# The place on VectorE of a b_lo split and a centring in a recurrent attention kernel

**Profiler page.** One profiled execution on the slowest core, in us unless ns is written; L12 is line 12 of the kernel. 1 busy time (PEld: TensorE's weight loads), 2 busy tenths in 40 slices (PEclk: granted clock), 3 DMA queues, 4 the chain that ended last, 5 costly groups with the idle time before them and its releaser, 6 DMA issues.

```text
span 1454.9 us, 26959 instructions
## 1 busy us (share of the span) xinstructions
PE 1400.7 (96%) x11537; PEld 957.0 (66%) x11537; DVE 806.7 (55%) x1183; ACT 415.3 (29%) x724; POOL 523.8 (36%) x492
## 2 busy tenths in 40 slices
PE   5999999999999999999999999999999999999998
PEld 2677676576765757667676665766667576575765
DVE  7884373736547375482736537365373754727424
ACT  6882222222322122222322322123231222212211
POOL 2522342334324333453334324353252334433331
PEclk9999999999999999999999999999999999999999
DMA  9421111021110301102021110211103011020000
GB/s 366 184 88 59 33 48 48 5 62 35 59 34 5 90 6 59 37 16 77 5 61 35 59 33 5 62 34 59 33 5 90 6 59 37 14 78 5 16 15 30
DMA packets 27769, 74.66 MB, mean 51 GB/s; under 512 B 6913, under 2 KB 10753, under 8 KB 27650
## 3 DMA queue, kind: packets, MB, share of 16 engines
q1 hardware_dynamic: 27360, 72.92, 16.2%
q10 hardware_dynamic: 290, 0.02, 0.0%
HBM read 56.12 MB, written 16.81 MB: 50 GB/s over the span
## 4 chain that ended last, share of the span: by engine, by line
PE 82%; DVE 12%; issue 2%; ACT 2%; DMA 1%; SPq 0%; POOL 0%; DVEq 0%; ACTq 0%; POOLq 0%
PE ring L453 31%; PE ring L569 15%; PE ring L439 13%; PE ring L465 10%; DVE b_lo L830 6%; PE att_ps L532 3%; PE att_ps L528 3%; PE att_ps L488 3%; DVE arena L867 2%; PE att_ps L510 2%; DVE y_odd L790 1%; PE ring L496 1%; DMA raw<-in_ffn_w 1%; ACT junk L1107 1%; DVE arena L902 1%
## 5 line engine op out<-in xcount | busy, mean ns | idle before, releaser
L453 PE MATMUL ring<-b_lo,qkv_q 128*128 128x256 f16 x2048 | 451.2, 273 | 0.0
L453 PE MATMUL ring<-b_hi,qkv_q 128*128 128x256 f16 x2048 | 451.2, 273 | 0.0
L453 PEld LDWEIGHTS ring<-b_hi,qkv_q 128*128 128x128 fp8e4 x2048 | 201.7, 98 | 27.7
L439 PE MATMUL ring<-ffn_q,a_hi 128*128 128x512 fp8e4 x480 | 193.7, 404 | 26.3 <-DVE gate_even L851 18.4
L453 PEld LDWEIGHTS ring<-b_lo,qkv_q 128*128 128x128 fp8e4 x2048 | 200.4, 98 | 27.9
L465 PE MATMUL ring<-qkv_q,b_hi 128*128 128x512 fp8e4 x512 | 194.2, 379 | 0.0
L465 PE MATMUL ring<-qkv_q,b_lo 128*128 128x512 fp8e4 x512 | 194.0, 379 | 0.0
L439 PE MATMUL ring<-ffn_q,a_lo 128*128 128x512 fp8e4 x480 | 192.8, 402 | 0.0
L569 PE MATMUL ring<-proj_q,o_hi 128*128 128x512 fp8e4 x496 | 188.1, 379 | 3.0 <-DVE o_lo L928 3.0
L569 PE MATMUL ring<-proj_q,o_lo 128*128 128x512 fp8e4 x496 | 188.0, 379 | 0.0
L867 DVE TENSOR_TENSOR arena<-att_ps,mask 128x512 f32<-128x512 f32 x128 | 79.5, 683 | 120.3 <-PE att_ps L488 119.9
(11 more groups left out here) (156 smaller groups left out, 1997.6 us busy)
## 6 DMA issues: line engine op xcount, KB each, us to landing
xt<-in_x SPq DMA_DIRECT2D x32, 512.0 KB, 3.4
out<-xt SPq DMA_DIRECT2D x31, 512.0 KB, 2.7
raw<-in_qkv_w SPq DMA_DIRECT2D x24, 512.0 KB, 15.8
y<-in_x_turned SPq DMA_DIRECT2D x14, 512.0 KB, 3.5
y_odd<-in_x_turned SPq DMA_DIRECT2D x14, 512.0 KB, 4.2
raw<-in_ffn_w SPq DMA_DIRECT2D x8, 512.0 KB, 9.6
norm_rows<-norm_out SPq DMA_DIRECT2D x28, 128.0 KB, 4.0
raw<-in_proj_w SPq DMA_DIRECT2D x6, 512.0 KB, 4.8
```

Source lines behind the costliest of these rows:

```text
L439: ins = pe.matmul(to, part[:, cb, ts], ffn_q[:, cb, cs], start=(cb == 0 and part is a_hi), stop=(cb == NCB - 1 and part is a_lo))
L453: ins = pe.matmul(ring[:, b, e * BT:(e + 1) * BT], qkv_q[:, cb, o:o + P], part[:, cb, :], start=(cb == 0 and part is b_hi), stop=(cb == NC ...
```

**Timings so far.**

| what | value |
|---|---|
| time, median of 3 runs | 1456.43 us (1456.24 to 1457.17) |
| the profiled execution's own time | 1456.12 us |
| its span | 1454.9 us |
| mean granted clock of TensorE | 0.986 |
| TensorE matmul busy | 1400.7 us (96%) |
| VectorE busy | 806.7 us (55%) |
| ScalarE busy | 415.3 us (29%) |
| GpSimd busy | 523.8 us (36%) |

**Computes.**

```python
xn = layernorm(x)                                    # x: 4 x 1024 tokens x 1024
h = rmsnorm(xn, qkv_norm_w)
q, k, v = split(h @ ternary(qkv_w).T)                # 16 heads of 64
for each chunk of 128 tokens:                        # 8 chunks per sequence, state S carried
    scores = (q k^T) * mask
    o = scale * (scores v + (q * lam_t) S)
    S = lam_T * S + (k * lam_rev)^T v
s = rmsnorm(rmsnorm(o, norm_w), proj_norm_w) @ ternary(proj_w).T
out = x + s * silu(xn @ ternary(ffn_w).T + ffn_b)
```

**Patch.** In iterations 2 to 14, VectorE's b_lo of the next first chunk (`split_b(i + 1, 0, *)`) and the centring of the next second chunk (`centre(i + 1, 1)`) leave the end of the first chunk's attention. The centring goes behind the decay of k in the second chunk, and the b_lo splits go around the split of o there. In iteration 1 only the splits move. On ScalarE the two b_hi of the next second chunk move behind the first silu and behind the high part of o.

```diff
--- before.py
+++ after.py
@@ -973,6 +973,8 @@
                     normalise(1, 0, again=True)
                 elif more and c == 0:
                     norm_stats(i + 1, 1)
+                if more and i > 1 and c == 1:
+                    centre(i + 1, 1)
                 if i > 1:
                     ffn_bias(i, c, 1)
                 if c == 1:
@@ -980,27 +982,28 @@
                     if i == 0:
                         take_b(1, 1, 0)
                     elif more:
-                        split_b(i + 1, 1, 0)
+                        split_b(i + 1, 0, 0)
                     split_o(i, 0)
                     if i == 0:
                         take_b(1, 1, 1)
-                        split_b(1, 1, 0)
+                    elif more:
+                        split_b(i + 1, 0, 1)
                     if more:
+                        split_b(i + 1, 1, 0)
                         split_b(i + 1, 1, 1)
                 weight_o(i, c, 0)
                 weight_o(i, c, 1)
                 if not is_last(g):
                     add_state(i, c)
                 if c == 0:
-                    for half in range(HALF):
-                        if i == 0:
-                            take_b(1, 0, half)
-                            if half == 0:
-                                normalise(1, 1, again=True)
-                        if more:
-                            split_b(i + 1, 0, half)
-                    if more and i > 0:
-                        centre(i + 1, 1)
+                    if i == 0:
+                        take_b(1, 0, 0)
+                        normalise(1, 1, again=True)
+                        split_b(1, 0, 0)
+                        take_b(1, 0, 1)
+                        split_b(1, 0, 1)
+                    elif i == 1:
+                        centre(2, 1)
                 else:
                     gate_out(i, 0, 0)
                     if not more:
@@ -1221,11 +1224,13 @@
 
             def attention(i, c):
                 more = i + 1 < NB
-                if more and i > 0:
-                    high_b(i + 1, c, 0)
-                    high_b(i + 1, c, 1)
+                if more and i > 0 and c == 0:
+                    high_b(i + 1, 0, 0)
+                    high_b(i + 1, 0, 1)
                 if i > 0:
                     silu(i, c, 0)
+                    if more and c == 1:
+                        high_b(i + 1, 1, 0)
                     silu(i, c, 1)
                 if (i, c) in V_EARLY:
                     v_out(i, 1, c)
@@ -1233,7 +1238,8 @@
                     high_o(i, 0)
                     if i == 0:
                         high_b(1, 1, 0)
-                        high_b(1, 1, 1)
+                    if more:
+                        high_b(i + 1, 1, 1)
                 square_o(i, c, 0)
                 square_o(i, c, 1)
                 if i == 0:
```

**Predicted.** TensorE, busy for 96% of the span, was taken as the bound. From 1456.4 us, 43 us went (26 us of waits, about 17 us of clock dips) and 3 us came back: 1416 us, range 1408 to 1430.

**After the run.** Faster: a run takes 2.9% less time than it did.

The kernel after the change takes 1412.49 us (median of 4 runs, 1412.02 to 1412.74); the kernel before, run beside it, 1456.34 us (1448.9 to 1457.17). The ratio is 0.971 with a 95% interval of 0.9678 to 0.9741: 44 us less.

The account below looks back on a forecast made before the run.

Parts of the forecast that it names:

- The idle time, predicted 26 us: Before the second ffn product of a second chunk: ten TensorE waits for the gate's bias on VectorE should go, 26 us.
- The clock, predicted 17 us: Behind those ten waits: the clock dips cost at least 1.7 us more each and should go too, about 17 us.
- Why b_lo was slow, predicted from GpSimd's work and rest: b_lo of the next first chunk: 1.16 us an operation while GpSimd works, 0.28 us for later ones while it rests.
- The size of the cause, read as 11.7 us taken away: Ahead of the second chunk's mask: about 11.7 us less VectorE work, so the gate's bias follows its product at once.
- The new place, predicted to hold what is moved: Behind the decay of k: centring, 2.4 us, fits the 3.5 us ffn product; b_lo, 0.28 us each, end in time.
- I give back 3 us for output projections that now wait a little for o_lo: Output projections: o_lo's slack was under half a microsecond, so they now wait a little, adding 3 us.
- The way to slower: Behind the decay of k: moved work meets GpSimd again, 1.16 us an operation, delaying output projections; about 1475 us, slower 0.03.

**Why the prediction was right, and where it missed.**

**The main cause.** Ten times in the kernel before, TensorE stood idle for up to 2.7 us before the second ffn product of a second chunk, 26.3 us in all, because the bank it writes was emptied late by the gate's bias on VectorE. VectorE was late because, between the first chunk's state and the second chunk's mask, it made eight b_lo in 9.25 us and then centred in 2.4 us. The change takes both out of that stretch. The span fell by 43.8 us: 26.8 us of idle time, and 17.0 us of busy time for the same matrix operations, since the clock no longer falls behind those waits. Either part of the move is enough or nearly so: the b_lo alone gave 1412.95 us, the centring alone 1415.9 us, against 1412.5 us for both.

**The idle time, predicted 26 us: right.** No wait of the ffn product for VectorE is left after the change.

**The clock, predicted 17 us: the sum right and the cause shown, the price of each wait not.** The prediction read a granted clock of 0.72 and 0.59 in two windows around waits, a part of each at 1.2 GHz, took "at least 1.7 us more for each" and multiplied by ten. In the kernel before, with waits of 2.6 to 2.7 us throughout, the ffn product behind them lost 1.4 to 1.7 us at seven places, 2.9 us at two and nothing at one, where it took 3.61 us. These add up to 17.0 us, so that the sum fits is partly luck: two long dips made up for the missing one. The cause was shown by a run. With the kernel before left as it was and only the waits filled with repeated k transposes, the ffn product ran at the full 2.4 GHz at all ten places and the kernel took 1440.0 us, 16 to 17 us less than the median before. So it is TensorE's standing idle that brings the dip, not this place of the kernel. The Trainium skill, "TensorE: Matmul & The Clock Gate", Part 1, says that the array's clock is gated by how busy it has recently been. The trace agrees: the clock fell behind nine of the ten waits, and behind none once they were filled.

**Why b_lo was slow, predicted from GpSimd's work and rest: right, and shown.** With GpSimd held back until these b_lo were done, and nothing else changed, eight took 2.19 us instead of 9.25. The page "SBUF — State Buffer" of the Trainium skill, section "SBUF: two separate sides", says that a VectorE instruction with two SBUF inputs and a GpSimd instruction that reads SBUF exclude each other, the later one waiting for the whole of the other. The b_lo has two such inputs, y and b_hi, and the trace agrees, as the durations below show. GpSimd's timeline in the kernel before, over the 9.25 us of b_lo:

```profile
789.00 2.27 POOL L1363 TENSOR_TENSOR arena<-arena,lam_T 64x512 f32<-64x512 f32 x2 [0.66 <-issue]
791.34 1.89 POOL L1376 TENSOR_TENSOR arena<-arena,cols 128x1024 f32<-128x1024 f32 x1
793.31 3.69 POOL L1380 TENSOR_TENSOR arena<-arena 128x1024 f32<-128x1024 f32 x2
797.15 0.85 POOL L1385 TENSOR_TENSOR sq_sum<-arena 128x256 f32<-128x256 f32 x1
```

The second decay of the state (L1363), the weighting of the squares and the two additions last 1.04, 1.89, 2.35 and 1.27 us one by one. A b_lo starts within 0.01 us of each of them (at 790.22, 791.33, 793.30 and 795.73 us), and these four last 1.19, 2.05, 2.51 and 1.42 us instead of 0.34: each is as long as the GpSimd instruction beside it and 0.15 or 0.16 us more. The same weighting takes 1.90 us later on, at 816.45 us, with no b_lo about: beside short b_lo it is nearly VectorE alone that pays.

**The size of the cause, read as 11.7 us taken away: true, but far more than was needed.** The waits were 2.6 us long, and either part of the change is close to that or above it. With only the b_lo moved the kernel took 1412.95 us, the same as the whole change; with only the centring moved, 2.4 us of work, 1415.9 us, with nine waits of at most 0.2 us left. The prediction took the two as one, and so couldn't say that one of them is nearly free to leave out.

**The new place, predicted to hold what is moved: right.** Four b_lo ahead of the split of o took 1.13 us, as those that stood there before; the centring fitted into the second ffn product; the last b_lo ended at 797.3 us, 4.3 us before the projection of q began at 801.6 us.

**The term that missed: "I give back 3 us for output projections that now wait a little for o_lo".** Nothing was given back. The waits of the output projection for o_lo were 3.0 us in five places before the change and 2.0 us in five after it. In the new order the gate's bias, the scaling and the split of o moved earlier together with the ffn product, and o_lo kept its slack: it ends at 794.14 us where the projection begins at 794.61, 0.47 us, and in the kernel before at 813.49 us for 813.95, 0.46 us. Without that term the sum is 1413.4 us, against 1412.5 measured.

**The way to slower** that the prediction named was that the moved work meets GpSimd again and costs 1.16 us an operation there. It did not happen. GpSimd in fact does 0.95 us of work in that place (window 786 to 792 us of the kernel after), and no b_lo took over 0.35 us.

**What stays open.** The dips are not the same at every wait, as told above, nor in every execution. In ten runs of the kernel before, taken beside the experiments, six took 1456.8 to 1459.3 us at a clock of 0.984 to 0.986, and four 1446.0 to 1447.1 us at 0.993 to 0.994, which is why the ratio's interval is as wide as it is. The order of work is the same in all, so what differs is most likely how many waits bring a dip and how long it lasts; no trace of the shorter kind was taken, and why one wait of 2.6 us brings a dip and another none isn't shown. Against those four runs the change brings 34 us rather than 44, and filling the waits 6 to 7 us rather than 17. After the change the spread is 0.7 us. The change of ScalarE's order was not tried alone; with GpSimd held back ScalarE kept its old order, and the ffn product's waits for VectorE were gone all the same, so it isn't what removed them.

**What to carry to other kernels.**

When TensorE waits for a late engine, look first at what that engine did just ahead, and whether its operations there take longer than the same operations elsewhere: here 1.16 us against 0.28 us pointed at GpSimd, and moving them to where GpSimd rests cut VectorE's busy time by 77 us. Price a wait of TensorE with the clock it costs, and read that at all of its places and not at two: here 26 us of waits brought another 17 us, unevenly. And measure the length of the wait before moving work: what is taken away beyond it wins nothing.

**What the runs showed of the hardware.**

- Behind nine of ten waits of 2.6 to 2.7 us TensorE fell to 1.2 GHz, within about 1 us after it had started again; behind the tenth it stayed at 2.4 GHz. In the run with GpSimd held back there were ten waits of 1.9 us on average, and the clock fell behind two of them, where the ffn product took 4.08 and 4.05 us instead of 3.45. TensorE's busy time there was 1388.4 us, 4.7 us over that of the changed kernel, where the longer waits cost 17.0 us; other executions of that kernel had a mean clock down to 0.992 and took up to 1441.7 us.
- Repeated f32 transposes, 3.55 us of them in a row, kept the clock at 1.00 through the ffn product behind them, at all ten places.
- VectorE and GpSimd slow each other in both directions. Beside short b_lo (0.34 us alone) GpSimd lost at most 0.12 us an instruction and VectorE took four times as long; beside the centring (1.2 us an operation alone) both lost, 1.89 to 2.76 us on GpSimd and 1.22 to 2.80 us on VectorE.
